# A transformer block on one core: order of the first two batches, place of the first maxima, two small extra reads

## The diff under test

Two reads of the first 8 columns of `tw1` and `wqkv` into a tile that nothing uses (`probe`) are issued by ScalarE's queue behind the read of the positions; the end waits for them. On TensorE the sums of batch 1 move from ahead of the projections to behind them. On DVE the gain and the scaling of batch 0 move ahead of the last two operations of the angle table, v of batch 0 is scaled after its rotated sums, and the cut of the first maxima is done by DVE, no longer by POOL.

```diff
+        probe = sb("probe", [P, 2, KT, 8])
...
+            sp.wait_ge(ld_probe, 16 * 2)
             sp.wait_ge(stored, 16 * len(y_parts))
...
             scales(tw1_s, ld_tw1, v_bank, scale1_done)
-            first_squares(1)
             pe.wait_ge(ld_wqkv, 16)
             project(0)
             project(1)
+            first_squares(1)
             pe.wait_ge(gain1_ready, KT)
             scales(tw2_s, ld_tw2, v_bank, scale2_done)
...
             act_e.dma_start(pos_i[:, :], pos).then_inc(ld_pos, 16)
+            act_e.dma_start(probe[:, 0, 0:KT, :], tw1.rearrange("(k p) n -> p k n", p=P)[:, :, 0:8]).then_inc(ld_probe, 16)
+            act_e.dma_start(probe[:, 1, 0:KT, :], wqkv.rearrange("(k p) n -> p k n", p=P)[:, :, 0:8]).then_inc(ld_probe, 16)
...
+            def scale_v(b):
+                ve.tensor_scalar(v[:, b, :], qkv_bank(b)[:, NR * HD:QKV], rstd1[:, b:b + 1], None, ALU.mult).then_inc(v_ready, 1)
+
             def add_turned(b):
-                ve.tensor_scalar(v[:, b, :], qkv_bank(b)[:, NR * HD:QKV], rstd1[:, b:b + 1], None, ALU.mult).then_inc(v_ready, 1)
+                if b > 0:
+                    scale_v(b)
...
+            gain(v_bank, C_LN1, gain1, scale1_done, 1, gain1_ready)
+            scale_x(0)
             ve.tensor_scalar(wrap[:, 0, :, :], angle[:, :, :], PI_LOW, -PI_LOW, ALU.min, ALU.max).then_inc(tab_step, 1)
             ve.scalar_tensor_tensor(out=wrap[:, 1, :, :], in0=angle[:, :, :], scalar=-1.0, in1=angle[:, :, :],
                                     op0=ALU.mult, op1=ALU.max).then_inc(tab_step, 1)
-            gain(v_bank, C_LN1, gain1, scale1_done, 1, gain1_ready)
-            scale_x(0)
             scale_x(1)
...
             rotate(0)
+            scale_v(0)
...
             maxima(0)
+            dve.wait_ge(top_ready, 1)
+            dve.wait_ge(topz_ready, 1)
+            ve.tensor_copy(top_cut[:, 0, :, 0:KT], top[:, 0, :, :]).then_inc(tophi_ready, 1)
+            dve.wait_ge(tophi_ready, 1)
+            ve.tensor_tensor(top_cut[:, 0, :, KT:2 * KT], top[:, 0, :, :], top_cut[:, 0, :, 0:KT].bitcast(F32),
+                             ALU.subtract).then_inc(topcut_ready, 1)
...
             add_squares(2)
-            cut_top(0)
             add_squares(3)
```

More of the change, by code:

```diff
@@ L138, in block_program @@
         ld_small, ld_pos, ld_tw1, ld_tw2 = sem("ld_small"), sem("ld_pos"), sem("ld_tw1"), sem("ld_tw2")
-        ld_wqkv, ld_ident = sem("ld_wqkv"), sem("ld_ident")
+        ld_wqkv, ld_ident, ld_probe = sem("ld_wqkv"), sem("ld_ident"), sem("ld_probe")
         ld_x = [sem(f"ld_x{i}") for i in range(PAIRS + 1)]
```

## What the kernel has to compute

```python
def ada_rms(x, t, w, tw):
    n = x * rsqrt(mean(square(x), axis=-1, keepdims=True) + EPS)
    return n * (w * (1.0 + t @ tw.T))[:, None, :]

h = ada_rms(x, cond, ln1_w, ln1_tw)
q, k, v = h @ Wq.T, h @ Wk.T, h @ Wv.T        # split in heads
q, k = apply_rope(q, pos), apply_rope(k, pos)  # cos and sin of pos * inv_freq
attn = softmax(q @ k.T / sqrt(32))
x = x + (attn @ v) @ Wo.T
h = ada_rms(x, cond, ln2_w, ln2_tw)
return x + (silu(h @ Wg.T) * (h @ Wu.T)) @ Wd.T
```

## Baseline

| | |
|---|---|
| time, median of 3 runs | 124.91 us (124.77 to 124.92) |
| the profiled execution | 124.81 us, its span 122.8 us |
| TensorE (PE) busy | 117.5 us, 96% |
| DVE busy | 77.0 us, 63% |
| ScalarE (ACT) busy | 57.7 us, 47% |
| GpSimd (POOL) busy | 32.4 us, 26% |
| DMA, mean over the span | 54 GB/s |
| chain that ended last | PE 90%, DMA 4%, SPq 1%, ACT 1% |

### Its profile

How to read it: one execution, slowest core, us unless ns; L and a number is a source line. 1 busy time by engine, 2 the same in 40 slices (tenths; PEclk the granted TensorE clock), 3 DMA queues, 4 the chain that set the end, 5 groups by cost and what they waited for, 6 DMA issues and landing times.

```text
span 122.8 us, 2180 instructions
## 1 busy us (share of the span) xinstructions
PE 117.5 (96%) x814; PEld 87.3 (71%) x814; DVE 77.0 (63%) x156; ACT 57.7 (47%) x112; POOL 32.4 (26%) x45
## 2 busy tenths in 40 slices
PE   6969999999999999999999999999999999999991
PEld 6747686766764645775878888887888887888870
DVE  2858976878975536479983928664366453255282
ACT  4495656887785678991623687410111101110100
POOL 1015718335442610069999200000000000000000
PEclk9999999999999999999999999999999999999999
DMA  3899990000000000000000000000400000000004
GB/s 53 214 308 392 388 378 29 3 0 5 3 5 0 0 5 0 0 0 0 0 5 0 0 0 0 0 0 0 171 0 5 0 0 0 0 0 3 0 0 171
DMA packets 5209, 6.57 MB, mean 54 GB/s; under 512 B 720, under 2 KB 3152, under 8 KB 5200
## 3 DMA queue, kind: packets, MB, share of 16 engines
q1 hardware_dynamic: 5056, 6.44, 15.5%
q10 hardware_dynamic: 144, 0.00, 0.1%
HBM read 5.40 MB, written 1.05 MB: 52 GB/s over the span
## 4 chain that ended last, share of the span: by engine, by line
PE 90%; DMA 4%; SPq 1%; ACT 1%; issue 0%; DVE 0%
PE r_banks L228 11%; PE r_banks L227 11%; PE r_banks L229 11%; PE x_bank L273 7%; PE x_bank L227 6%; PE x_bank L228 6%; PE x_bank L229 6%; PE r_banks L301 4%; DMA wqkv_s<-in_wqkv 4%; PE x_bank L342 3%; PE r_banks L316 3%; PE y_bank L284 3%; PE x_bank L348 3%; PE v_bank L342 2%; PE x_bank L356 2%; PE v_bank L348 1%
## 5 line engine op out<-in xcount | busy, mean ns | idle before, releaser
L570 ACT ACTIVATE gate<-r_banks 128x512 f32<-128x512 f32 x16 | 9.4, 595 | 36.6 <-PE r_banks L229 30.2
L749 DVE TENSOR_TENSOR act<-r_banks,gate 128x512 f32<-128x512 f32 x16 | 11.0, 689 | 21.7 <-PE r_banks L229 16.5
L227 PE MATMUL r_banks<-h_h,w_h 128*128 128x512 f32 x60 | 24.1, 401 | 0.0
L228 PE MATMUL r_banks<-h_l,w_h 128*128 128x512 f32 x60 | 23.8, 397 | 0.0
L229 PE MATMUL r_banks<-h_h,w_l 128*128 128x512 f32 x60 | 23.6, 393 | 0.0
L858 POOL TENSOR_TENSOR w_l<-w_s,w_h 128x512 fp32r<-128x512 f32 x12 | 16.7, 1407 | 15.2 <-ACT w_h L491 15.2
L753 DVE TENSOR_TENSOR act_l<-act,act_h 128x512 fp32r<-128x512 f32 x16 | 14.0, 874 | 0.5
L227 PEld LDWEIGHTS r_banks<-h_h,w_h 128*128 128x128 f32 x60 | 11.3, 188 | 3.0 <-issue 0.2
L228 PEld LDWEIGHTS r_banks<-h_l,w_h 128*128 128x128 f32 x60 | 11.3, 188 | 2.8 <-issue 0.2
L229 PEld LDWEIGHTS r_banks<-h_h,w_l 128*128 128x128 f32 x60 | 11.3, 188 | 2.7
L227 PE MATMUL x_bank<-act_h,w_h 128*128 128x512 f32 x30 | 11.9, 398 | 0.0
(11 more groups left out here) (127 smaller groups left out, 180.6 us busy)
## 6 DMA issues: line engine op xcount, KB each, us to landing
w_s<-in_weights SPq DMA_DIRECT2D x13, 256.0 KB, 6.6
x<-in_x_t SPq DMA_DIRECT2D x3, 256.0 KB, 5.7
out_t<-x SPq DMA_DIRECT2D x3, 256.0 KB, 2.1
tw_s<-in_tw SPq DMA_DIRECT2D x2, 256.0 KB, 4.2
wqkv_s<-in_wqkv SPq DMA_DIRECT2D x1, 320.0 KB, 5.3
x<-in_x_t SPq DMA_DIRECT2D x2, 128.0 KB, 3.0
out_t<-x SPq DMA_DIRECT2D x2, 128.0 KB, 1.9
ident<-in_consts SPq DMA_DIRECT2D x1, 64.0 KB, 5.2
```

The costliest lines, as they stand in the source:

```text
L227: pe.matmul(dst, wh, xh, start=first, stop=False)
L228: pe.matmul(dst, wh, xl, start=False, stop=False)
L570: nc.scalar.activation(gate[:, n % 2, :], r_banks[:, n % 2, :], ACT.Silu).then_inc(g_free, 1)
L749: ve.tensor_tensor(act[:, n % 2, :], r_banks[:, 2 + n % 2, :], gate[:, n % 2, :], ALU.mult).then_inc(u_free, 1)
```

## Measured

New time over old: 1.0036, so close to no change.

The changed kernel takes 125.22 us (median of 20 runs, 124.35 to 126.24) against 124.75 us for the kernel before (20 runs, 124.28 to 125.33). The ratio is 1.0036, with a 95% interval from 1.0019 to 1.0053: slower by about 0.45 us. All ratios leave out the few executions more than 1.5% longer than the fastest of their kernel, two of these 20, so they differ a little from those of the medians. The profiled execution took 125.2 us, its span 123.1 us.

What follows compares the result with a forecast made beforehand. The prediction took the wqkv transfer (landing at 7.97), then TensorE from 8.01 us, to set the end. Sums 0.55 + reads 0.2 - cut 0.1 = 0.65 us slower: 125.5 us, range 124.2 to 126.1.

Steps and rivals of the forecast that it cites:

- The sums moved behind the projections: TensorE: four matmuls, run in free time before, would lie on the path behind the projections; 0.55 us added of 0.71.
- The small reads: DMA ahead of or among the wqkv packets: some 540 more packets would make wqkv land 0.2 us later.
- the strongest rival: Early DMA: small reads pay first-access costs beforehand, wqkv lands about 1 us earlier, end near 124.4 us; faster given 0.32.
- The cut on DVE: First cut of the maxima: gains at most TensorE's 0.13 us gap ahead of the second scores; taken as 0.1 us.
- Scaling batch 0 earlier: DVE, before the projections: no gain by itself, since norm of batches 0 and 1 was written by 7.62, ahead of wqkv.
- the prediction's other two terms: The wqkv landing 0.2 us later from the small reads, and 0.1 us gained by the first cut on DVE.

## Review

### Why the prediction was right

**The main cause.** The sums of batch 1, four matmuls of 0.44 us, now stand on TensorE's path between the projections and the scales of the second norm, where TensorE has no gap; before, the same matmuls ran while it waited for wqkv. In the profile of the changed kernel the path from the start of the projections to the transpose of the second cut of maxima grew from 10.77 to 11.14 us. With the two small reads and the moved sums as the only changes it grew to 11.17 us, and the kernel took 1.0027 of the time before (1.0010 to 1.0044). With the moved sums alone it took 1.0019 (0.9996 to 1.0041), which by itself cannot be told from none.

**A second cause, of like size, runs beside it.** Putting the sums back in the changed kernel did not make it faster (1.0051, 1.0030 to 1.0071). There the cut of the first maxima on DVE sets the time. It delays DVE's turn of batches 2 and 3 (the angle table times the norm's root) until POOL has just started its last sum of squares, and the turn then takes 0.80 us in place of 0.25. DVE's 0.69 us of slack ahead of the second maxima is used up and TensorE waits 0.30 us for their cut. One added wait that keeps the two apart, with the cut still on DVE, brought 1.0051 down to 1.0011 (0.9988 to 1.0034); with sums and cut both as before and the rest of the change kept the ratio was 1.0012 (0.9991 to 1.0033). The whole change took 1.0036, hardly more than the moved sums and no more than the cut. This fits two parallel chains, of which each hides most of the other's cost, so that undoing one of them shows little. The Trainium skill, page "SBUF — State Buffer", section "Who interferes with whom", says that a VectorE instruction with two SBUF inputs and a GpSimd instruction that reads SBUF exclude each other, the first holding the access for its whole length; the trace of the changed kernel with the sums put back agrees, with the turn held to 15.64 and POOL's sum of squares ended at 15.52.

Point by point:

- The sums moved behind the projections were taken at +0.55 us, because they then lie on TensorE's path: right in kind, too high in size; 0.37 to 0.40 on the path, 0.44 by the chain. The figure came from busy time with overlap.
- The small reads were taken to delay the landing of wqkv by 0.2 us. No delay shows: alone they gave 1.0009 (0.9989 to 1.0028), which does not exclude 0.2 us, but the transfer landed 5.0 us after issue, 5.3 in the trace before. Nor did they pay a cost of first accesses, which was the strongest rival: the changed kernel without them also had 5.0 us, and its time (1.0043, 1.0025 to 1.0060) cannot be told from that with them.
- The cut on DVE was taken at -0.1 us, "at most TensorE's 0.13 us gap". This step failed: the gap is unchanged at 0.13 us, and in the trace before POOL's cut had ended 0.25 us ahead of it, so the cut did not make it. The cut lengthened DVE's chain instead: with the sums ahead of the projections and the angle table in its old order the kernel with the cut on DVE took 1.0046 (1.0025 to 1.0067). The prediction looked at the cut's consumer and not at what stands behind it on DVE, nor at what POOL does earlier when it is rid of the cut.
- Scaling batch 0 earlier "gains nothing by itself": it did not bring the projections forward. Missed was what it pushes back: the last two operations of the angle table wait behind TensorE's scales, so that the first sine started at 8.21 and not at 7.39 us (at 7.62 with the same order in an execution in which TensorE sped up earlier). The turn of batch 0 then fell into POOL's scaling of batches 2 and 3 and took 0.51 us in place of 0.21, a meeting of the same kind. Undoing this while the sums stood ahead and the cut stayed on DVE moved the ratio only from 1.0051 to 1.0046, so its price is not measurable here.

The forecast of +0.65 us (125.5 us) was near the measured +0.45 (125.22 us) partly by luck. Of the 0.65 us, 0.15 was too much for the sums, the 0.2 of the reads did not show, and the 0.1 gained by the cut did not come; 0.40 is left. The direction came from the one term that was right in kind. That the cut's true price did not come on top of it is luck: it lies on a chain beside the sums. With the sums ahead, the prediction's other two terms would have given +0.1 us, and the kernel took 125.27 against 124.70 us.

**Left open.** How much the cut adds in the changed kernel itself: with the cut back on POOL and all else changed it took 1.0021 (0.9994 to 1.0048), which can be told neither from the whole change nor from no cost. In the changed kernel's profiled execution the sums set the path and DVE's turn of batches 2 and 3 was not held: it took 0.25 us, POOL's sum of squares 0.84. In that of the same kernel without the reads the turn was held, 0.79 us, and TensorE waited 0.30 us for the second cut. In how many executions the one chain sets the end, and in how many the other, was not measured.

### What to carry to other kernels

Work moved out of an idle stretch of the bounding engine costs about its length (here 0.40 us of 0.44), unless what ended the stretch really comes earlier; check that first. When an operation is taken from one engine to another, look at both queues behind it: the receiver's next instruction comes later and the giver's next comes earlier, and the two may now meet. When undoing the suspected part changes nothing, look for a second chain of about the same length before dropping the suspicion.

### What the runs showed of the hardware

A start that differs by some hundredths of a microsecond decided who waits. With POOL's sum of squares ahead by 0.04 to 0.05 us DVE's turn took 0.79 to 0.80 us. In the changed kernel's profile the records have both starting within 0.01 us, and POOL was the one held (0.84 us in place of 0.72):

```profile
15.08 0.25 DVE L675 TENSOR_TENSOR turn<-trig,rstd 128x96 f32<-128x96 f32 x1
...
15.07 0.84 POOL L897 TENSOR_TENSOR square<-square 128x256 f32<-128x256 f32 x1 [0.64 <-ACT square L500]
```

The two reads in pieces of 32 bytes, 544 packets more on queue 10, raised its share from 0.1% to 0.3% of 16 engines' span and moved nothing that could be measured. Over all traces wqkv landed 4.4 to 5.5 us after issue, with the small reads in both extremes.

The same four matmuls of batch 0's sums took 0.71 us in the trace before and 1.23 in that after, though the granted clock reads 1.00 in both stretches and TensorE's program is the same up to there. The weight loads show what differed (weight loads of one line: count, then ns least/median/most, and first and last start; before, after, and the kernel with the moved sums alone):

```profile
L259 PEld LDWEIGHTS r_banks<-ones,square x8: 186/190/192, 4.5 to 6.5; 128*128 128x128 f32 x8
...
L261 PEld LDWEIGHTS r_banks<-ones,square x4: 290/334/338, 4.4 to 5.0; 128*128 128x128 f32 x4
...
L273 PEld LDWEIGHTS x_bank<-wqkv_s,norm x10: 186/337/338, 7.6 to 13.3; 128*128 128x128 f32 x10
```

The third kernel's loads took 337 to 338 ns where the record reads 0.50, from 8 to 11 us. In every trace here the loads of the matmuls of ones, which TensorE runs from 1 us on, took 333 ns too (mean from 2.0 to 3.4 us), and those behind the speed-up 186 to 193. So TensorE starts as if at the lower level (1.2 GHz) while the record reads 1.00, and it sped up at about 3.9 to 6.7 us, by 4.5 in the trace before and near 6.1 in that after. The runs do not show why it differs.
